# A selective scan beside an expert layer on one core: the carried state taken by a tensor_reduce, and the scan's scatter-adds issued in pairs

**Trace summary.** How to read it: one execution, slowest core, us unless ns; L and a number is a source line. 1 busy time by engine, 2 the same in 40 slices (tenths; PEclk the granted TensorE clock), 3 DMA queues, 4 the chain that set the end, 5 groups by cost and what they waited for, 6 DMA issues and landing times. The chain is left out here.

```text
span 839.3 us, 15764 instructions
## 1 busy us (share of the span) xinstructions
PE 669.0 (80%) x4538; PEld 427.9 (51%) x4539; DVE 708.5 (84%) x883; ACT 431.8 (51%) x926; POOL 597.9 (71%) x372
## 2 busy tenths in 40 slices
PE   3734896698799788978888798889889888989880
PEld 1414643255465455655555465555556555655550
DVE  5769784499999999999999999999999999997110
ACT  1314774565566555645655574556457545753220
POOL 4728700148778788887978888798879788887632
PEclk9966965699999999999999999999899988999995
DMA  7972698879746634754575466447536734662322
GB/s 228 368 249 86 190 305 248 269 220 254 161 87 146 141 82 90 167 125 88 108 159 115 81 141 128 105 92 154 111 83 139 160 83 81 144 131 32 43 33 25
DMA packets 76844, 118.62 MB, mean 141 GB/s; under 512 B 22456, under 2 KB 56848, under 8 KB 74512
## 3 DMA queue, kind: packets, MB, share of 16 engines
q1 hardware_dynamic: 54656, 90.95, 40.1%
q0 software_dynamic: 19824, 27.16, 18.8%
q10 hardware_dynamic: 2336, 0.15, 0.2%
HBM read 82.87 MB, written 35.27 MB: 141 GB/s over the span
## 5 line engine op out<-in xcount | busy, mean ns | idle before, releaser
L535 POOL TENSOR_TENSOR ring<-ring,bc 128x1024 f32<-128x1024 f32 x128 | 314.7, 2604 | 21.0 <-DVE state L1048 19.7
L1044 DVE TENSOR_TENSOR_SCAN ring<-ring,state,pb 128x512 f32<-128x512 f32 x256 | 313.8, 1267 | 4.6
L652 ACT ACTIVATE ring<-late,aneg 128x512 f32<-128x512 f32 x256 | 164.0, 718 | 12.8 <-DMA late<-dd_d 12.6
L1035 DVE TENSOR_TENSOR pb<-fb,bc 128x1024 f32<-128x1024 f32 x128 | 157.3, 1229 | 3.0
L1281 PE MATMUL py<-w2x,pool 128*128 x568 | 144.1, 400 | 0.5 <-ACT pool L724 0.3
L1264 PE MATMUL fa<-w,pool 128*128 x284 | 136.2, 602 | 4.3 <-issue 3.0
L506 POOL DMA_INDIRECT out_dram<-pool,meta x71 | 112.7, 1588 | 32.3 <-issue 17.7
L1264 PE MATMUL fb<-w,pool 128*128 x284 | 134.6, 597 | 0.0
L486 POOL DMA_INDIRECT pool<-xn_d,meta x71 | 71.4, 1005 | 77.9 <-issue 51.7
L1281 PEld LDWEIGHTS py<-w2x,pool 128*128 128x128 f32 x568 | 110.3, 205 | 14.7 <-issue 1.0
L1207 PE MATMUL py<-ring,fold 128*32 128x128 f32 x2048 | 74.8, 290 | 48.2 <-POOL ring L535 48.2
(11 more groups left out here) (214 smaller groups left out, 791.9 us busy)
## 6 DMA issues: line engine op xcount, KB each, us to landing
late<-dd_d SPq DMA_DIRECT2D x256, 128.0 KB
bc<-bc_d SPq DMA_DIRECT2D x72, 256.0 KB
w<-in_L_ffn_w_dram SPq DMA_DIRECT2D x16, 512.0 KB, 7.9
ring<-in_L_attn_x_dram SPq DMA_DIRECT2D x8, 512.0 KB, 4.3
out_dram<-ring SPq DMA_DIRECT2D x8, 512.0 KB, 7.2
xn_d<-w2x SPq DMA_DIRECT2D x8, 512.0 KB, 8.0
dd_d<-pool SPq DMA_DIRECT2D x8, 512.0 KB, 5.8
dd_d<-ring SPq DMA_DIRECT2D x8, 512.0 KB, 5.1
```

Source lines behind the costliest of these rows:

```text
L535: ins = po.tensor_tensor(r, r, c_rows, ALU.mult)
L652: ins = ac.activation(ring[:, g % RING, n, :], dd[:, g % 2, 0, :], ACT.Exp, scale=aneg[:, NH * g + n:NH * g + n + 1])
L1035: ve.tensor_tensor(pb[:, :].rearrange("p (n c) -> p n c", n=2), pd[:, :].rearrange("p (o c) -> p o c", o=1).to_broadcast([P, 2, CH]), b_ro ...
L1044: ve.tensor_tensor_scan(r, r, pb[:, CH * m:CH * m + CH], state[:, NH * g + n:NH * g + n + 1], ALU.mult, ALU.add).then_inc(S["scan_done"], 1)
```

**Timings so far.**

| | before |
|---|---|
| median of 3 runs | 848.57 us (846.79 to 849.06) |
| the profiled execution's own time | 841.05 us |
| its span | 839.3 us |
| DVE busy | 708.5 us (84%), 883 instructions |
| PE busy | 669.0 us (80%) |
| POOL busy | 597.9 us (71%) |
| ACT busy | 431.8 us (51%) |
| granted clock of PE, mean | 0.907 of full |

**Computes.**

```python
xn = layernorm(x)                                    # x: (2, 2048, 256), float32
# attention part: rows sorted by bucket, then a Mamba scan over 256 channels x 16 states
u = xn[sort_idx].T ; delta, Bm, Cm = projections(u)
def step(h, inp):
    dA = exp(delta_t[..., None] * A)
    h = dA * h + (delta_t * u_t)[..., None] * B_t    # h starts at 0 for each of the 2 batches
    return h, einsum('bdn,bn->bd', h, C_t)
y = scan(step) + D * u                               # put back by inv_idx
# expert part: 8 experts, top 2 of each token, hidden 512
f = sum_k p_k * (silu(xn @ w1[e_k]) * (xn @ w3[e_k])) @ w2[e_k]
out = x + y[inv_idx] + f
```

**Patch.** The copy of the last scan column becomes a `tensor_reduce` (maximum over one element), without the factor; the factor's table is gone, DVE's loop over chunks is cut in two at the batch's end, and `state` is cleared there by a memset. On POOL the four scan adds of a chunk go out in units 3 and 7, two in each; they come after the first product, which in those units covers one state of four (the second covers three), and the second add of a pair doesn't wait for the first. In the sync engine's prologue, two of the four first `meta` loads and the first two loads of `dd` are issued at c == 5 in place of c == 3.

```diff
-SCAN_STEPS = (3, 4, 6, 7)
+SCAN_STEPS = (3, 3, 7, 7)
...
                 if c == NCH // 2 - 1:
                     sp.wait_ge(S["tab_ready"], 1)
-                    for j in range(4):
-                        if j >= 2:
-                            sp.wait_ge(meta_in[j % 2], 16)
+                    for j in range(2):
                         load_meta(j, j, j % 2)
...
-                if c == 3:
+                if c == 5:
+                    for j in range(2, 4):
+                        sp.wait_ge(meta_in[j % 2], 16)
+                        load_meta(j, j, j % 2)
                     for h in range(KC):
                         sp.wait_ge(S[f"dd_put0{h}"], 16)
                     load_dd(0, 0)
...
-            def add_scan(turn, c, n):
+            def add_scan(turn, c, n, beside=0):
...
-                po.wait_ge(S["added"], landed(turn - 1))
+                po.wait_ge(S["added"], landed(turn - 1 - beside))
...
-                    if s in SCAN_STEPS and not isinstance(c, int):
-                        add_scan(expert_turn(c, s) - 1, c - 1, SCAN_STEPS.index(s))
                     po.wait_ge(S["h_ready"], unit_index(c, s) + 1)
...
-                    for half in range(2):
-                        states = slice(NH // 2 * half, NH // 2 * (half + 1))
+                    adds = [n for n in range(TPC) if SCAN_STEPS[n] == s and not isinstance(c, int)]
+                    split = 1 if adds else NH // 2
+                    for states in (slice(0, split), slice(split, NH)):
...
                         ins = po.tensor_tensor(r, r, c_rows, ALU.mult)
+                        if states.start == 0:
+                            for k, n in enumerate(adds):
+                                add_scan(expert_turn(c, s) - len(adds) + k, c - 1, n, k)
                     ins.then_inc(S["hc_done"], 1)
...
-                go_on = keep[:, c + 1:c + 2] if isinstance(c, int) else keep[:, bass.ds(c + 1, 1)]
-                ve.tensor_scalar(state[:, NH * g:NH * g + NH], ring[:, g % RING, :, CH - 1], go_on, None,
-                                 ALU.mult).then_inc(S["h_ready"], 1)
+                ve.tensor_reduce(state[:, NH * g:NH * g + NH], ring[:, g % RING, :, CH - 1:CH], AX, ALU.max).then_inc(S["h_ready"], 1)
...
-            with ve.Fori(1, NCH) as c:
+            with ve.Fori(1, CPB) as c:
+                turn(c)
+            ve.wait_ge(S["h_ready"], G * CPB)
+            ve.memset(state[:, :], 0.0).then_inc(S["state_cleared"], 1)
+            ve.wait_ge(S["state_cleared"], 1)
+            with ve.Fori(CPB, NCH) as c:
                 turn(c)
```

More of the change, by code:

```diff
@@ L94, in program @@
         state = sb("state", [P, G * NH])
-        keep = sb("keep", [P, NCH + 1])
         aneg = sb("aneg", [P, G * NH])
@@ L229, in program @@
         pr_xd pr_dp0 pr_dp1 pr_dh0 pr_dh1 pr_ab pr_ex pr_ln pr_de pr_du bc_put0 bc_put1 dd_put00 dd_put01 dd_put10
-        dd_put11 pr_ids pr_re bc_in dd_in0 dd_in1 exp_done du_put dbu_done scan_done h_ready hc_done sum_done y1_done
+        dd_put11 pr_ids pr_re bc_in dd_in0 dd_in1 exp_done du_put dbu_done scan_done h_ready hc_done sum_done state_cleared y1_done
         ytr_done ya_done yb_done idb_done meta_in0 meta_in1 xr_in0 xr_in1 xr_in2 xr_in3 xtr_done xt_done a_done b_done tanh_done s1_done silu_done
@@ L809, in _ @@
             ve.memset(state[:, :], 0.0)
-            ve.memset(cpT[:, :], 0.0)
-            link(ve.memset(keep[:, :], 1.0))
-            ve.memset(keep[:, CPB:CPB + 1], 0.0).then_inc(S["dve_const"], 1)
+            link(ve.memset(cpT[:, :], 0.0))
+            ve.engine_nop().then_inc(S["dve_const"], 1)
             ve.wait_ge(S["const_in"], 16 * CONST_LOADS)
```

**After the run.** Run time went down by 3.7%.

The changed kernel takes 817.9 us (median of 4 runs, 817.1 to 820.49) against 848.82 us before: a ratio of 0.9631, 95% interval 0.958 to 0.9682.

The account below looks back on a forecast made before the run. The prediction took POOL's pace, 75.7 us a chunk against DVE's 71.7, to bound the loop. Held copies of 26.7 us, less 2.5 us for memset, second loop and lag, gave 848.6 - 24.2 = 824.4 us, range 819 to 835.

Parts of the forecast that it names:

- POOL sets the pace, through the scan adds: Loop: four scan adds, each waiting 1.75 us, make POOL's chunk 75.7 us against DVE's 71.7; pairs bring it to 69.8.
- The loop carries 26.7 us of held copies: Loop on DVE: mean unit 9.38 us against 8.96 without a held state copy, 0.42 us over 63 units.
- both parts lead to DVE's own pace: Loop: paired adds put POOL's chunk below DVE's, and the reduce takes about 0.23 us, expected not to wait for POOL.
- The later prologue loads should not matter: Sync engine's prologue: issuing some meta and dd loads later was given no effect on the time.
- The sum: Whole kernel: 26.7 us of held copies less 2.5 us for memset, second loop and POOL's lag: 848.6 - 24.2 = 824.4 us.
- The tail should stay: After the last unit: the tail of 71 us was to remain unchanged.

**Why the prediction came out right in direction and too small.**

**POOL sets the pace, through the scan adds: right, and the main cause.** The prediction said that a chunk of eight units cost POOL 75.7 us against DVE's 71.7, because each of four scan adds waited 1.75 us for the landing of the scatter-add ahead of it, and that pairs would bring POOL below DVE. With the paired adds alone the kernel took 823.72 us against 848.54 (ratio 0.9693, 0.9664 to 0.9723): 24.8 us of the 30.9 us. The adds are a strict sequence: an add went out only when the one ahead had landed, in the median 3.8 us after its issue for an expert tile's add and 4.5 us for a scan add. Between two expert adds 7.8 us apart that costs nothing; a scan add put between them makes an interval shorter than a landing, and POOL stood 1.75 us for it. When the single adds were only moved behind the first product, the gain was 10.1 us (836.88 against 846.98), because the expert add behind then waited in its turn. With pairs ahead of the products it was 21.3 us (825.69 against 846.98). So it is the number of landings that POOL waits out one by one which costs, more than where each add stands.

**"The loop carries 26.7 us of held copies", and "both parts lead to DVE's own pace": wrong for the reduce.** The state copy's holds, up to 2.17 us, were read as time to be had back. With the reduce alone no copy was held (157 to 161 ns in all 64) and the kernel took 848.25 us against 848.54, ratio 0.9984 (0.9964 to 1.0005): nothing. The hold was the place where DVE waited for POOL's pace; without it DVE waited for ACT and PE, 24.1 us over 520 us of the loop, and on the timeline one such wait goes back, by way of ACT, to the landing of a scan add that POOL had issued. In the run with the single adds moved behind the first product the copies were held 18.4 us less in all, and the loop was only 6.7 us shorter. What was expected of the instruction itself held: it doesn't wait for POOL. The Trainium skill's page "SBUF — State Buffer", section "Who interferes with whom", says that a `tensor_scalar` can take the port pair shared with GpSimd, that whoever comes second then waits for the other's whole instruction, and that a `tensor_reduce` on trn2 never contends. The traces agree, with 2.17 us for the longest held copy and 0.16 us for a reduce in the middle of a 5.22 us stretch of products. With the pairs there, the reduce's own part is small: between the traces of the pairs alone and of the whole change the loop goes from 572.9 to 568.55 us, 4.35 us, which fits 71 ns less in each of 64 units (4.5 us). By the medians 24.8 us (pairs alone) and 3.2 us (prologue alone) of 30.9 us leave some 2.9 us for it, an estimate, as pairs and prologue without the reduce were not run.

**"The later prologue loads should not matter": wrong, and the term that put the time below the range.** The sum had these loads at nothing, and gave no reason. Moving them alone gave 845.31 us against 848.54 (ratio 0.9954, 0.9928 to 0.998), 3.2 us; the measured 817.9 us lies 1.1 us below the range. The sync engine no longer stands for two small loads' landing and eight issues before it asks for the last chunk's rows; it asks 2.4 us after the meta loads begin, not 10.2, and a gap on ACT of 6.45 to 7.30 us in every trace with the old order is gone. In the traces the first state copy comes at 178.35 and 179.2 us with the new order and at 181.0 to 183.2 us with the old one (the early profiled execution left aside), about 3 us as in the timed runs.

**"The tail should stay": missed by a little.** It went from 71.2 to 68.4 us. From the end of POOL's product for the last unit to the end of the program it is 59.0 us in both traces (780.35 to 839.3 and 756.32 to 815.3), so all 2.8 us are POOL's lag behind DVE's last state copy, 12.25 us from that copy's start before and 9.42 us now. The tail varies, too: with the old loop and the new prologue it was 69.3 us.

**The sum.** The forecast was 24.2 us, all of it in the loop. There it came close: 591.15 - 24.2 = 566.95 us by that sum, 568.55 us measured, most of it by way of the pairs (572.9 us with them alone). The traces of the kernel before and after show 22.6 us in the loop and 2.8 in the tail; the prologue is worth 3.2 by its own run. Together 28.6 of the measured 30.9. Part of the rest lies in the execution that the forecast was read from: the same loop took 591.15 us in it and 594.6 us in the run with the new prologue alone, so the loop may have had more to give than it showed. That the two traces differ by 24.0 us, almost the forecast, is luck and no confirmation of it: the profiled execution of before came to the loop 4 to 6 us earlier than the other executions with its prologue, without a standstill of about 3 us that they had and with its clock at full where theirs had fallen (1.00 against 0.87 to 0.92 over 20 us), which hid the prologue's gain in that comparison.

**What to carry to other kernels.**

A wait that shows on the busiest engine need not cost anything by itself: ask what pace the thing waited for has, per round of the loop, before counting the wait as gain; if that pace is the longer one, removing the wait only moves it. In a chain of transfers where each must land before the next goes out, count the landings in a round and the intervals that are shorter than a landing; here, letting two that touch different rows go side by side saved 21.3 us, and hiding the wait ahead of each single add 10.1 us. And a sum read from one profiled execution is tied to that execution: set its own time beside the timed median first.

**What the runs showed of the hardware.**

- A tensor_reduce over one element serves as a copy of four strided float32 columns: 159 ns against 230 for the tensor_scalar with a factor, and it runs beside POOL's products (157 to 163 ns in all 64), where a held tensor_scalar ended 0.04 us after the product that ran (400.24 against 400.20 us in the kernel before).
- Two indirect scatter-adds side by side cost POOL no more than their issue (1.60 and 1.56 us, 0.31 us apart). The landing of a scan add took 3.7 / 4.5 / 6.5 us (min, median, max) before and 3.8 / 4.2 / 6.2 with the pairs alone: two in flight did not land later than one. The Trainium skill's page "DMA: Bandwidth & Descriptors", section "Rules for kernel authors", says that an accumulating transfer must wait for an earlier one that touches the same bytes. The two adds of a pair put down different tokens, so that wait isn't owed between them; no run here tried adds that overlap.
- One stretch of the same prologue went differently from execution to execution: in six of seven traces ACT, PE and DVE stood still for some 3 us, with the clock granted to PE at 1.00 as that began and at 0.50 by 108 us (mean over 20 us: 0.85 to 0.92); in the seventh there was no standstill, the clock stayed at 1.00 for these 20 us, and the meta loads behind began some 6 us earlier than in the four others of the same order. What the standstill waited for is open.
